# Attention row maxima of even heads from stacked 128-row tiles, one key tile later

### What does this kernel compute?

```python
xn = group_norm(x, 32 groups)
q, k, v = split(xn @ qkv_w + qkv_b)          # 12 heads of 64
q, k = rope(q), rope(k)                      # t * cos + rot_half(t) * sin
attn = softmax(q @ k.T * 64 ** -0.5)         # 1024 x 1024 for each head
out = x + (attn @ v) @ proj_w + proj_b
```

### Which lines change?

The maxima of even heads are computed from `qa[0]` and `ka[0]` (128 rows) instead of rows 0 to 63 of `q_hi` and `k_hi`, except the first eight of the kernel (pair 0, head 0, first query half), which stay as they were. The first maximum of an even head now waits until the transfers into `qa[0]` and `ka[0]` have landed, where it waited for the rounding of q and k. The eight maxima of the next pair's first half, which lay 1, 2, 2, 2, 1 in tiles 24 to 28, lie 2, 2, 2, 2 in tiles 25 to 28; their row stays in tile 29. The number of matmuls and reductions is unchanged.

```diff
@@ Y_PLAN
-    24: [mx(0, 0, 0, 1)], 25: [mx(0, 0, 1, 1), mx(0, 0, 2, 1)], 26: [mx(0, 0, 3, 1), mx(0, 0, 4, 1)],
-    27: [mx(0, 0, 5, 1), mx(0, 0, 6, 1)], 28: [mx(0, 0, 7, 1)], 29: [("sum", 2), row(0, 0, 1)],
+    25: [mx(0, 0, 0, 1), mx(0, 0, 1, 1)], 26: [mx(0, 0, 2, 1), mx(0, 0, 3, 1)],
+    27: [mx(0, 0, 4, 1), mx(0, 0, 5, 1)], 28: [mx(0, 0, 6, 1), mx(0, 0, 7, 1)], 29: [("sum", 2), row(0, 0, 1)],
@@ y_job (TensorE)
-                    queries, keys = (hi["q"][0:D, :], hi["k"][0:D, :]) if h == 0 else (qa[h][:], ka[h][:])
-                    if i == 0 and half == 0:
+                    early = (e, h, half) == (0, 0, 0)
+                    queries, keys = (hi["q"][0:D, :], hi["k"][0:D, :]) if early else (qa[h][:], ka[h][:])
+                    if i == 0 and (half == 0 or (e, h) == (0, 0)):
                         for o in "qk":
-                            pe.wait_ge(*((qkhi_done[o], e + 1) if h == 0 else (set_load[h][o], (e + 1) * SET[o])))
+                            pe.wait_ge(*((qkhi_done[o], e + 1) if early else (set_load[h][o], (e + 1) * SET[o])))
```

### What does the profiler show before the change?

The page is one execution under the profiler, slowest core; times in us unless marked ns, Lnnn a source line. Parts: engine busy times, 40 slices in busy tenths (PEclk is TensorE's granted clock), DMA queues, the critical chain, the costliest instruction groups (busy, mean ns, idle before and its releaser), DMA issues.

```text
span 571.9 us, 6935 instructions; the slowest of 8 cores (561.1 to 571.9 us)
## 1 busy us (share of the span) xinstructions
PE 514.8 (90%) x2086; PEld 376.3 (66%) x2086; DVE 457.2 (80%) x627; ACT 348.8 (61%) x606; POOL 337.7 (59%) x185
## 2 busy tenths in 40 slices
PE   0599998989998999998999998999988978899997
PEld 0487666755686856776756876667766646677775
DVE  6665679689789989889997899678899689866665
ACT  0622466778476677866676786577676586554630
POOL 1100058668458796676995589667769686625510
PEclk9999799899899999998999999799998977999999
DMA  8537501231521434213506224233134362300007
GB/s 247 130 93 183 134 7 43 64 70 36 123 65 35 104 76 101 66 37 85 110 19 139 66 65 96 54 82 82 39 76 92 130 165 85 137 19 2 19 11 220
DMA packets 24228, 48.71 MB, mean 85 GB/s; under 512 B 9344, under 2 KB 9344, under 8 KB 24192
## 3 DMA queue, kind: packets, MB, share of 16 engines
q1 hardware_dynamic: 24192, 48.28, 33.0%
HBM read 19.80 MB, written 3.19 MB: 40 GB/s over the span
## 4 chain that ended last, share of the span: by engine, by line
PE 59%; DVE 25%; issue 8%; ACT 3%; DMA 3%; SPq 1%; POOL 0%; DVEq 0%; ACTq 0%
PE bx L979 16%; PE by L1083 7%; DVE maxes L812 7%; PE u L1060 5%; PE bx L997 5%; DVE p_lo L791 5%; PE u L1054 5%; PE st L1041 5%; PE st L1042 5%; PE st L979 4%; DVE raw_k L797 3%; DMA att<-xT 2%; DVE w_lo L780 2%; DVE neg_m L819 2%; DVE raw_q L797 2%
## 5 line engine op out<-in xcount | busy, mean ns | idle before, releaser
L594 ACT ACTIVATE p_hi<-st 128x512 fp32r<-128x512 f32 x192 | 114.6, 597 | 107.2 <-PE st L1042 105.8
L812 DVE TENSOR_REDUCE maxes<-by 128x1 f32<-128x512 f32 x192 | 125.0, 682 | 46.0 <-PE by L1083 45.5
L791 DVE TENSOR_TENSOR p_lo<-st,p_hi 128x512 fp32r<-128x512 f32 x192 | 129.4, 680 | 17.9 <-ACT st L595 17.5
L515 POOL TENSOR_TENSOR acc<-acc,p_hi 128x1024 f32<-128x1024 f32 x46 | 115.9, 2519 | 40.6 <-ACT p_hi L594 36.3
L595 ACT ACTIVATE st<-st 128x512 f32<-128x512 f32 x192 | 114.2, 595 | 0.0
L1060 PE MATMUL u<-p_lo,vs 128*128 128x512 f32 x192 | 80.1, 417 | 10.3 <-DVE p_lo L791 9.3
L512 POOL TENSOR_TENSOR acc<-p_hi 128x1024 f32<-128x1024 f32 x23 | 57.6, 2506 | 51.8 <-ACT p_hi L594 51.8
L1054 PE MATMUL u<-p_hi,vs 128*128 128x512 f32 x192 | 81.2, 423 | 1.3 <-issue 1.2
L1041 PE MATMUL st<-qa,ka 128*128 128x512 f32 x192 | 78.2, 407 | 2.5 <-ACT qb L632 2.5
L1042 PE MATMUL st<-qb,kb 65*128 65x512 f32 x192 | 78.0, 406 | 0.0
L979 PE MATMUL bx<-xn_hi,w_hi 128*128 128x512 f32 x174 | 74.2, 427 | 0.0
(11 more groups left out here) (209 smaller groups left out, 866.1 us busy)
## 6 DMA issues: line engine op xcount, KB each, us to landing
w_raw<-wqkv SPq DMA_DIRECT2D x16, 384.0 KB, 3.8
ka<-k_hi SPq DMA_DIRECT2D x24, 256.0 KB, 4.5
att<-xT SPq DMA_DIRECT2D x6, 512.0 KB, 8.6
rot<-raw_q SPq DMA_DIRECT2D x48, 64.0 KB, 2.0
qa<-q_hi SPq DMA_DIRECT2D x12, 256.0 KB, 3.0
qb<-q_hi SPq DMA_DIRECT2D x12, 256.0 KB, 3.7
qa<-raw_q SPq DMA_DIRECT2D x12, 256.0 KB, 4.3
kb<-raw_k SPq DMA_DIRECT2D x12, 256.0 KB, 4.1
```

The lines of the kernel that those rows point to most:

```text
L515: g.tensor_tensor(acc[:], acc[:], p_hi[:, 2 * r:2 * r + 2], ALU.add).then_inc(acc_done, 1)
L594: a.activation(p_hi[:, k], st[:, n % ST], ACT.Exp, scale=SCALE).then_inc(hi_done, 1)
L791: v.tensor_tensor(p_lo[:, n % (KT // 2)], st[:, n % ST], p_hi[:, i % KT], ALU.subtract).then_inc(lo_done, 1)
L812: v.tensor_reduce(maxes[:, i // 2, i % 2:i % 2 + 1], by[:, bank], AX.X, ALU.max, negate=True).then_inc(y_free[bank], 1)
```

### What were the times without the change?

| what | value |
|---|---|
| median of the timed runs | 574.23 us |
| profiled execution, slowest core / fastest core | 571.9 / 561.1 us |
| TensorE matmuls / VectorE / ScalarE / GpSimd busy | 90% / 80% / 61% / 59% |
| mean granted TensorE clock, die 0 / die 1 | 0.964 / 0.967 |
| TensorE busy in 150 to 170 us and in 190 to 210 us | 19.73 and 19.25 us |
| granted clock in 439 to 447, 447 to 456, 462 to 470 us | 0.79, 1.00, 0.62 |
| VectorE: a reduction of maxima / a low part of the probabilities | 682 / 680 ns, 192 of each |
| transfer `ka<-k_hi`, issue to landing, median | 4.5 us |

### What was expected?

TensorE was taken to set the pace mid-kernel (busy 19.73 of 20 us in one window). Of 17.6 us saved there, 9 were let through, about 1.8 for each of five pairs: 565 us, range 557 to 573.

### Did it help?

New time over old: 0.9732, so faster.

The changed kernel takes 559.17 us (median, 557.81 to 572.24) against 573.94 for the kernel before in the same comparison: 14.8 us less, ratio 0.9732, 95% interval 0.9691 to 0.9774. The medians count every execution, the ratios and intervals only the fast ones: in one of the changed kernel's four (572.24 us) the cores of one die were granted a lower clock, and the other three took 557.81 to 560.22 us. In the profiled executions the slowest core went from 571.9 to 556.1 us and the mean of the eight cores from 567.0 to 554.1.

What follows compares the result with a forecast made beforehand.

Steps and rivals of the forecast that it cites:

- The price of TensorE time: Around even heads' maxima: a pair of 64-row maxima costs TensorE 0.4 us beyond its columns, 44 pairs make 17.6 us.
- How much reaches the end: Whole kernel: 9 of the 17.6 us get through, about 1.8 us for each of five pairs; the last gains nothing.
- VectorE's hold on them: Tiles 25 to 28: two maxima each give VectorE about 2.0 us a tile, against 1.4 to 2.1 of TensorE.
- the way to the other side: Tiles 25 to 28: VectorE-caused idling drops the clock, about 1.5 us twice a pair; row delays scores; 581 us, slower 0.05.
- The later start: Maxima starting in tile 25: hides the copies into the stacked tiles (k's take 4.5 us), no new wait expected.

### Why the forecast held, and where its size was off

**The main cause.** A matmul that contracts 64 rows, set among matmuls of 128, cost TensorE 0.4 us beyond its columns for each group of one or two, and the change turned 88 such maxima (49 groups of one or two) into the 128-row form. With the tiles, places and waits of the changed kernel kept and only the row count set back to 64, the time was 577.06 us against 559.17, so the whole gain was gone. With 96 rows it was 557.97. With the new places alone, 64 rows kept, it was 577.63, slower than before by 0.4 to 0.9%; with the 128-row form alone, in the old places, it was 562.78. So it is the row count, not the tile, the wait or the place.

**The price of TensorE time: right.** The forecast read 0.4 us a pair from the starts (1.32 us for four starts where 0.92 is the neighbours' pitch) and made it 17.6 us (44 pairs). After the change the same four starts took 0.92 us. The kernel before had 49 groups and not 44, as the first and the last of the eight maxima of the first query half stood alone in each of five pairs of heads, and a single one costs as much as a pair: by the same price 19.6 us. That the row count alone was worth 17.9 us at the end (577.06 against 559.17) is close to 17.6 by luck: half of the cores of the 64-row kernel lost 7.3 us more in one stretch of eight tiles at the half clock, 23.3 us where the others took 16.05, and the cores without that stretch lost only 7.2 against the mean core of the changed kernel. The mean durations (481 against 408 ns) would have given 88 x 73 ns = 6.4 us: matmuls overlap, and the price shows in the distance of starts, also at the neighbours. The Trainium skill, in "TensorEngine Tiling (Array Packing)", section "Key Properties", says that changing the tiling mode, not merely the tile, drains TensorE. The trace agrees in this: the 0.4 us is paid once a group, alike for one maximum and for two, and 65 and 96 rows pay nothing; no run here shows the drain itself, or that a 64-row operand is such a change of mode.

**How much reaches the end: the step that was mis-sized.** The forecast let 9 of the 17.6 us through, evenly, 1.8 us for each of five pairs of heads; 14.8 arrived, inside the forecast range of 557 to 573 us and about two thirds more than the 9. It was not even either. Of 32 key tiles of a pair of heads, tiles 0 to 7 gave 2.85, 1.90, 1.82 and 1.05 us in the four middle pairs, where their four groups are worth 1.6 each; that some gave more is part clock (five of the cores took 21.1 us in the first of them, three 19.55, and all 17.7 after), part 0.27 us of TensorE's idle time that went too, and part not isolated. Tiles 24 to 31 gave nothing in the first three pairs, as VectorE's hold on them suggested, and 3.7 and 1.05 us in the next two; the 3.7 us went with the clock there (0.87 to 0.88 in seven cores before, 0.92 to 1.00 after). The forecast had called tiles 0 to 3 as full for VectorE as 25 to 28, from one wait of 1.14 us in the last pair, which has no q, k and v products to make there; the middle pairs have them, and TensorE, idle for only 0.27 us in these tiles before and not at all after, sets their pace.

**The clock was left out of the sum.** It appeared only as the way to the other side, but it moved for the kernel. A simple account, span times (1 - granted clock) averaged over the cores, went from 20.1 to 16.4 us, and the rest from 547.0 to 537.7. It overstates, since half clock costs nothing where TensorE would wait, but it makes about 4 of the 13 us of the mean core a matter of clock; the slowest core gained about 2 to 3 us more than the mean one. By this account 9.3 us came without the clock, near the forecast's 9, though from other places than it had named, and the term that was missing is the clock, put at nothing. Why the clock came out better here was not isolated.

**The later start: right that it hides the copies, and worth more than a small wait.** The 128-row form without the new places took 562.78 us, so the places are worth 3.6 us beside it and cost 3.5 without it. The intervals of the two ratios to before, 0.9784 to 0.9819 and 0.9691 to 0.9774, do not meet. In the old places TensorE waited for the copies of k 1.43 us in the first pair of heads, not at all in the second and 0.45 to 0.57 us in the next three, where 1 to 2 us in each of five were expected; in two of them it went on at the lower clock. These are one core's; those of the others lie within 0.1 us of them, but for two cores that did not wait in the fourth pair. The account of the clock was 20.6 us there against 16.4, and the rest alike (537.3 and 537.7). So what the places bring beside the 128-row form lies nearly all in the granted clock, by that account.

**The way to the other side** was seen, small: TensorE waited 0.91 us for VectorE's last maxima ahead of the row, and the clock was then half for about 3 us. Tiles 24 to 31 of the second and third pairs came out as long as before although TensorE had less to do in them: it idled 0.9 to 1.0 us near their end for VectorE's maxima or its low part of the probabilities (0.8 before), and was granted 0.86 to 0.96 of the clock, but for one core in the third pair, where it had had all of it. In the first pair the clock stayed full, and waits for VectorE took up the saving. The last pair took 1.2 us more than before.

**What stays open.** With the 128-row form in tiles 0 to 3 alone the kernel took 565.75 us (ratio to before 0.9725 to 0.9880): most of the gain comes from there, but the share is not measured closely, as part of it was lost again in half-clock stretches of some cores.

### What carries over to other kernels?

Price a matmul by the distance of starts around it, neighbours included, not by its mean duration. Where an operand with 64 rows sits among 128-row matmuls and a 128-row tile with the same meaning is at hand (or any with more than 64 rows, as the 96-row run shows), try the wider one: the extra rows cost nothing and the change of form does. Then ask stretch by stretch who sets the pace: 2.8 us more of TensorE time cost 0.6 us in a stretch where TensorE had idled 1.9 us, and 3.0 us in one where it had idled less than 0.8. And look at every core before a run's time is taken for the price of an edit: a half-clock stretch in some of them made 7 us of the slowest.

### What did the hardware show that was not expected?

- The clock can be granted at half for a long stretch in which TensorE is shown busy throughout: from 134 to 149 us in core 7 of the kernel with the new places alone, where six of eight cores took 23.3 us for eight tiles that the other two did in 16.05. The idle time ahead of it does not tell the two apart: core 7 had idled 0.69, 0.86 and 0.20 us just before, and core 1 of the same run 0.68, 0.88 and 0.20 and kept its clock, as did all eight cores of the changed kernel with 0.67 to 0.69, 0.86 to 0.88 and 0.20. The stretch came only in the two kernels with 64-row maxima in the new places, in six and in four of eight cores. What decides was not isolated.
- Extra 64-row work can go with a better clock: with the odd heads' maxima at 64 rows the clock account fell to 11.2 us (16.4 in the changed kernel) while the rest rose from 537.7 to 551.6, so that the mean core lost 8.7 us and the kernel 10. Why the clock rose was not isolated.
- A matmul of 65 or 96 rows keeps the 0.23 us pitch among 128-row ones; one of 64 rows does not.
